# An early-fusion transformer kernel: both attentions' projections in rounded and rest parts, with the low-rank factors multiplied once in the setup

**Trace summary.** How to read it: one execution, slowest core, us unless ns; L and a number is a source line. 1 busy time by engine, 2 the same in 40 slices (tenths; PEclk the granted TensorE clock), 3 DMA queues, 4 the chain that set the end, 5 groups by cost and what they waited for, 6 DMA issues and landing times. The chain is left out here.

```text
span 4594.5 us, 77772 instructions
## 1 busy us (share of the span) xinstructions
PE 4277.7 (93%) x26706; PEld 3303.2 (72%) x26706; DVE 2864.9 (62%) x8055; ACT 2257.5 (49%) x5154; POOL 2361.8 (51%) x2439
## 2 busy tenths in 40 slices
PE   2799999999999999999999999999999699999999
PEld 1566666766666666666666667666666489999999
DVE  4476777777777767676767677676775333333333
ACT  1455555555555555555555555555554233333333
POOL 2345555555555555555555555555553245555555
PEclk8799999999999999999999999999999799999999
DMA  8500000000000000000000000000000022222221
GB/s 161 93 8 10 16 9 12 9 12 10 11 11 11 11 11 13 8 13 10 15 11 13 9 12 9 12 9 12 11 9 9 16 70 48 64 74 64 72 63 21
DMA packets 158998, 122.08 MB, mean 27 GB/s; under 512 B 63807, under 2 KB 150358, under 8 KB 158614
## 3 DMA queue, kind: packets, MB, share of 16 engines
q1 hardware_dynamic: 123990, 80.19, 8.1%
q0 software_dynamic: 34624, 36.92, 3.1%
HBM read 76.75 MB, written 74.58 MB: 33 GB/s over the span
## 5 line engine op out<-in xcount | busy, mean ns | idle before, releaser
L760 ACT ACTIVATE probs<-bank_a 128x384 f32<-128x384 f32 (+2 forms) x1728 | 692.0, 453 | 671.0 <-PE bank_a L857 425.8
L1104 DVE TENSOR_REDUCE neg_max<-bank_v 128x1 f32<-128x352 f32 (+3 forms) x1728 | 777.2, 491 | 198.2 <-PE bank_v L832 107.0
L652 POOL TENSOR_SCALAR gate_tanh<-gate_tanh 128x384 f32<-128x384 f32 x320 | 382.2, 1195 | 679.9 <-ACT gate_tanh L777 677.1
L832 PE MATMUL bank_v<-heads_t 50*128 50x352 f32 (+4 forms) x1728 | 402.0, 401 | 77.3 <-DVE neg_max L1104 55.0
L875 PE MATMUL bank_o<-probs,v 128*32 128x384 f32 (+3 forms) x3456 | 441.6, 481 | 4.0 <-ACT sums_t L765 0.3
L832 PEld LDWEIGHTS bank_v<-heads_t 50*128 50x128 f32 (+1 forms) x1728 | 215.1, 194 | 301.3 <-DVE neg_max L1104 142.7
L857 PE MATMUL bank_a<-heads_t 50*128 50x384 f32 (+3 forms) x1728 | 388.2, 386 | 45.3 <-ACT probs L760 38.7
L619 POOL TENSOR_TENSOR rstd<-ve,pow_half 128x3 f32<-128x3 f32 x128 | 113.8, 889 | 578.0 <-DVE ve L1043 576.0
L1406 POOL DMA_INDIRECT out_tokens<-res,token x232 | 230.9, 995 | 331.8 <-DVE res L1592 281.8
L983 PE MATMUL bank_a<-ffn_x,w_ffn 128*128 128x384 f32 x1600 | 389.9, 377 | 0.0
L992 PE MATMUL bank_v<-w_down,hid 128*128 128x192 f32 x1920 | 365.2, 342 | 3.1 <-DVE h_y L1260 1.4
(11 more groups left out here) (227 smaller groups left out, 8934.2 us busy)
## 6 DMA issues: line engine op xcount, KB each, us to landing
xs_dram<-zeros SPq DMA_DIRECT2D x29, 780.0 KB, 19.4
rows<-xs_dram SPq DMA_DIRECT2D x232, 96.0 KB
out_tokens<-h_z SPq DMA_DIRECT2D x32, 288.0 KB, 2.3
rows<-xs_dram SPq DMA_DIRECT2D x232, 33.5 KB
raw<-in_w SPq DMA_DIRECT2D x8, 512.0 KB, 3.9
raw<-in_w SPq DMA_DIRECT2D x16, 256.0 KB, 5.2
sofar<-out_tokens,token POOLq DMA_INDIRECT x232
out_tokens<-res,token POOLq DMA_INDIRECT x232
```

What stands on the lines that cost most here:

```text
L652: step(pool.tensor_scalar(gate_tanh[:, m, :], gate_tanh[:, m, :], 1.0, None, ALU.add))
L760: act.activation(probs[:, n % NPROBS, i, lo:T], empty("score", k, g, kt, i)[:, lo:T], ACT.Exp, scale=DHS[k] ** -0.5).then_inc(a_free, 1)
L832: mm = pe.matmul(bank[:, 0:keys], heads_t[k][r:r + rows, b, tile[t]], heads_t[k][r:r + rows, 6 + b, 0:keys], start=True, stop=(k == 0))
L1104: dve.tensor_reduce(neg_max[k][g % 2][:, t, at:at + 1], bank[:, 0:keys], AX.X, ALU.max, negate=True).then_inc(v_free, 1)
```

**Timings so far.**

| | us |
|---|---|
| median of 3 runs | 4603.84 |
| lowest and highest | 4586.52, 4605.22 |
| profiled execution | 4596.28 |
| its span, first to last instruction | 4594.5 |
| PE busy | 4277.7 (93%) |
| DVE busy | 2864.9 (62%) |
| ACT busy | 2257.5 (49%) |
| POOL busy | 2361.8 (51%) |
| mean granted TensorE clock | 0.949 |

**Reference program.**

```python
# layer 0 attention: 12 heads of 16, 352 context and 32 latent tokens
q, kv = heads(layernorm(h) @ Wq), heads(layernorm(h) @ Wkv)      # 192x192 each
q, kv = rope(q), rope(kv)
...
# layer 0 FFN: 5 experts, silu(x @ gate) * (x @ up) @ down, top 2
# layer 1 attention: 6 heads of 32, causal, low-rank projections
q = layernorm(h) @ qA @ qB      # qA 192x48, qB 48x192; the same for k and v
# layer 1 FFN: 8 experts of 512, top 2, with a capacity
```

**Modification.** Setup: `w_qkv` is loaded with 128 and 64 rows (the 64 twice), then split into rounded part, rest, and a third block. The low-rank factors are transposed and multiplied on PE (qA x qB and so on), and the 192 x 576 product is split in the same way into `w_1`. SP waits for two memsets instead of four, and POOL drops four memsets. Two more loads are issued.

Per image: unit `xt` 0 and 2 first has ACT copy the last 64 features once more behind the tile's 192. PE then makes two banks with 128-column transposes (four in one, two in the other). ACT writes the rounded parts and DVE the rests into one tile `heads_x`, shared by the streams x and z. Unit `low_rank` is gone. `qk 0` is five float32r matmuls of 384 columns a tile, `qk 1` five of 384 and five of 192. `half_gate` is gone: ACT writes the half gate to `hid`. The `neg_max` tiles of the second attention are 64 columns wide instead of 128. `ORDER` and `ORDER_OF_ONE` are new.

```diff
-ORDER = ("zzwxzyzzzzzyyzzxyzyxzxxzyxzxxzyzzyyzzxyzzxzyxzzxzyzzzzzzzzxxzzxzyzzzxzxzxyzxyxyxxzxxyxxz"
...
+SHIFT_COLS = (P, 64)
...
+ORDER = ("wzzyzzzzyzyxyzzyzxxzxxzyxzxxzxyzyxyzxzzyyyzzzzxzxzzyxzxzyzzzxzxyzzzxzyzxzzzxzzxxzxxyxxzx"
...
-    z = [("carry", 3), ("xt", 2), ("low_rank",), *heads_in_rows(1), *attention(1)]
+    z = [("carry", 3), ("xt", 2), *heads_in_rows(1), *attention(1)]
...
+        elif what == "xt" and at[0] != 3:
+            v += [(r, "xt", *at, i) for i in range(2)]
...
-        elif what == "low_rank":
-            a.append((r, "r_qk",))
-            v.append((r, "r_v",))
...
-        w_qkv = sb("w_qkv", [KH, 2, 2 * D])
+        w_qkv = sb("w_qkv", [P, 3, 2 * D], F32R)
...
+        w_1 = sb("w_1", [P, 3, 3 * D], F32R)
...
-        xt_of = [sb(f"xt{i}", [KH + 1, 2, T]) for i in range(2)]
...
+        heads_x = sb("heads_x", [P, 4, T], F32R)
...
+                dve.wait_ge(left_turned, 2)
...
+                    dve.tensor_copy(w1_left_t[:, i:i + n, D:2 * P], turned[:, :, P:D]).then_inc(left_ready, 1)
+                whole = [(w_qkv[:, n, :], heads_raw[n // 2]) for n in (0, 2)]
+                for to, src in whole:
+                    dve.tensor_copy(to, src).then_inc(heads_split, 1)
...
+                made = [(w_1[:, 0, 0:2 * D], bank_a[2][:, 0:2 * D]), (w_1[:, 0, 2 * D:3 * D], bank_a[1][:, 0:D]),
+                        (w_1[:, 2, 0:2 * D], bank_v[2][:, 0:2 * D]), (w_1[:, 2, 2 * D:3 * D], bank_a[1][:, D:2 * D])]
+                for to, src in made:
+                    dve.tensor_copy(to, src).then_inc(heads_split, 1)
+                dve.wait_ge(heads_split, 6)
+                dve.tensor_tensor(w_qkv[:, 1, :], heads_raw[0], w_qkv[:, 0, :].bitcast(F32), ALU.subtract
+                                  ).then_inc(heads_split, 1)
...
+                for i in range(3):
+                    for k in range(2):
+                        at = (2 * (i % 2) + k) * KH
+                        mm = pe.transpose(bank_a[i // 2][0:RANK, at:at + KH], w1_left[:, i, k, :], ident[0:KH, 0:KH])
+                    if i:
+                        mm.then_inc(left_turned, 1)
+                pe.wait_ge(left_ready, 4)
...
+                        elif what == "xt" and at[0] != 3:
+                            k, = at
+                            if had("w_y"[k], r):
+                                act.wait_ge(xn_ready[k], NT * nth["w_y"[k]][r])
+                            act.activation(xn[k][:, :, D:2 * P], xn[k][:, :, P:D], ACT.Copy).then_inc(twice[k // 2], 1)
+                            use = head_uses.index((r, k // 2))
+                            if use:
+                                r0, k0 = head_uses[use - 1]
+                                act.wait_ge(v_full, V[r0, "qk", k0, NT - 1] + 1)
+                                if k0 == 1:
+                                    act.wait_ge(a_full, A[r0, "v1", NT - 1] + 1)
+                            for i in range(2):
+                                act.wait_ge(v_full, V[r, "xt", k, i] + 1)
+                                act.activation(heads_tiles(i)[:, :, 0:4:2], heads_bank(r, k, i), ACT.Copy
+                                               ).then_inc(heads_high, 1)
...
-                        elif what == "low_rank":
-                            act.activation(r_qk, empty("r_qk")[0:64 + RANK, 0:T], ACT.Copy).then_inc(a_free, 1)
...
-                            act.activation(half_gate[:, m, :], bank[:, 0:T], ACT.Copy, scale=0.5
+                            if e >= 2:
+                                act.wait_ge(v_full, V[r, "down", e - 2, NT - 1] + 1)
+                            elif had("y", r):
+                                act.wait_ge(v_full, V[r - 1, "down", E0 - 1, NT - 1] + 1)
+                            act.activation(hid[:, e % 2, m, :], bank[:, 0:T], ACT.Copy, scale=0.5
...
-                            mm = pe.transpose(bank[:, tile[t]], neg_max[k][g % 2][:, t, :], ident[:])
+                            mm = pe.transpose(bank[0:SHIFT_COLS[k], tile[t]], neg_max[k][g % 2][:, t, :], ident[:])
...
+                                pe.wait_ge(twice[k // 2], nth["xz"[k // 2]][r] + 1)
+                                for t in range(NT):
+                                    if t != 1:
+                                        bank = fill_v("xt", k, t // 2)
+                                    for b in range(2):
+                                        o = (t % 2 * 2 + b) * P
+                                        mm = pe.transpose(bank[:, o:o + P], xn[k][:, t, b * P:(b + 1) * P], ident[:])
+                                    if t:
+                                        mm.then_inc(v_full, 1)
...
                         elif what == "qk":
                             k, t = at
+                            emptied_v("xt", 2 * k, 1)
                             if k == 0:
-                                halves_ready("xt", 0)
-                                project(fill_v("qk", 0, t)[:, 0:2 * D], xt[0], tile[t], w_qkv, slice(0, 2 * D), 0
-                                        ).then_inc(v_full, 1)
+                                bank = fill_v("qk", 0, t)
+                                for n, (xb, wb) in enumerate(products):
+                                    mm = pe.matmul(bank[:, 0:2 * D], heads_x[:, xb, tile[t]], w_qkv[:, wb, :],
+                                                   start=(n == 0), stop=(n == len(products) - 1))
+                                mm.then_inc(v_full, 1)
                             else:
-                                emptied_a("r_qk")
-                                emptied_v("r_v")
-                                pe.matmul(fill_v("qk", 1, t)[:, 0:2 * D], r_qk[:, tile[t]], w_b[:], start=True,
-                                          stop=True).then_inc(v_full, 1)
-                                pe.matmul(fill_a("v1", t)[:, 0:D], r_v[:, tile[t]], w_vb[:], start=True, stop=True
-                                          ).then_inc(a_full, 1)
+                                for bank, cols, full in ((fill_v("qk", 1, t), slice(0, 2 * D), v_full),
+                                                         (fill_a("v1", t), slice(2 * D, 3 * D), a_full)):
+                                    for n, (xb, wb) in enumerate(products):
+                                        mm = pe.matmul(bank[:, 0:cols.stop - cols.start], heads_x[:, xb, tile[t]],
+                                                       w_1[:, wb, cols], start=(n == 0), stop=(n == len(products) - 1))
+                                    mm.then_inc(full, 1)
...
+                        elif what == "xt" and at[0] != 3:
+                            k, = at
+                            for i in range(2):
+                                dve.wait_ge(heads_high, 2 * head_uses.index((r, k // 2)) + i + 1)
+                                dve.tensor_tensor(heads_tiles(i)[:, :, 1:4:2], heads_bank(r, k, i),
+                                                  heads_tiles(i)[:, :, 0:4:2].bitcast(F32), ALU.subtract
+                                                  ).then_inc(v_free, 1)
```

More of the change, by code:

```diff
@@ L288, in token_stages @@
         heads_t = [sb(f"heads_t{k}", [P, 12, T], F32R) for k in range(2)]
-        neg_max = [[sb(f"neg_max{k}_{i}", [P, NT, P]) for i in range(2)] for k in range(2)]
+        neg_max = [[sb(f"neg_max{k}_{i}", [P, NT, SHIFT_COLS[k]]) for i in range(2)] for k in range(2)]
         identr = sb("identr", [P, P], F32R)
@@ L362, in token_stages @@
                hid[:].rearrange("p a m n -> p (a m n)")[:, 0:n_gate + 8]]
+        free = probs[:].rearrange("p a t n -> p (a t n)")[:, n_gate + 8:]
+        heads_raw = [free[:, i * 2 * D:(i + 1) * 2 * D] for i in range(2)]
+        w1_left = free[0:KH, 4 * D:4 * D + 6 * RANK].rearrange("p (i k n) -> p i k n", i=3, k=2)
+        w1_right, w1_left_t = (sums_t[1 - i][:].rearrange("p a n -> p (a n)")[0:RANK, 0:3 * n].rearrange(
+            "p (i n) -> p i n", i=3) for i, n in enumerate((D, 2 * P)))
         ffn_cols = (slice(0, n_gate + 8), slice(n_gate + 8, 2 * n_gate + 8))
@@ L395, in _ @@
             def _(pool):
-                pool.memset(w_a[:], 0.0).then_inc(set_p, 1)
-                pool.memset(w_b[:], 0.0).then_inc(set_p, 1)
                 for i in range(2):
                     pool.memset(raw[i][:, router_cols], 0.0).then_inc(set_p, 1)
-                for i in range(2):
-                    pool.memset(xt_of[i][:], 1.0).then_inc(set_p, 1)
                 pool.memset(att_t[:], 1.0).then_inc(set_p, 1)
@@ L474, in _ @@
             def _(pe):
+                pe.wait_ge(ident_ready, 1)
+                pe.wait_ge(loaded, 16 * len(loads))
+                for i in range(3):
[5 more added lines that the diff above has]
+                pe.wait_ge(left_ready, 4)
+                for bank, at, i, half, last in (
+                        (bank_a[2], 0, 0, 0, 0), (bank_a[2], D, 1, 0, 1), (bank_v[2], 0, 0, 1, 0), (bank_v[2], D, 1, 1, 1),
```

(24 more changed lines are left out.)

59 lines of the change are left out of this document (33 added, 26 removed).

**Predicted.** PE was taken as the bound, busy 95% of the steady stretch. From 4596 us, 115 less PE work, 22 new waits and 2 setup gave 4505 profiled, forecast as 4508, range 4462 to 4562.

**Effect.** Faster: a run takes 1.6% less time than it did.

The median of four runs is 4519.95 us (4507.02 to 4525.26) against 4597.76 for the kernel before, run beside it: a ratio of 0.9836 with a 95% interval of 0.9818 to 0.9853. The medians lie 78 us apart, where the forecast stood 96 under the median shown and 88 under the profiled execution. The profiled execution took 4522.09 us and spans 4520.3, 74 less than before's 4594.5.

The account below looks back on a forecast made before the run.

Parts of the forecast that it names:

- PE work: Projections of x and z: cheaper float32r matmuls and no low_rank take 115 us (100 to 133) off PE over 32 images.
- Rivals 3 and 4: PE's projections: weight loads in the open, about 4630 us (chance 0.04); 192-column matmuls at float32 pace, 4611 us (0.05).
- Items at nothing: PE's xt transposes and narrower neg_max transposes, costed at nothing with 5 us either way; half gate in hid, also nothing.
- the setup +2 (0 to 5): Setup: DVE's idle 6.5 us about holds its twelve added instructions; two loads and two hand-overs add 2 us.
- Net +22 us (-20 to +60): PE's new waits: 32 us over about 15 passes, less 10 us of old waits that go.
- Start of a pass +1.0: Before z's transposes: ACT's copy, 0.45 us, and a missing score unit, 0.55, lengthen PE's 1.08 us wait by 1.0.
- Middle +0.5: Middle of a pass: group, which sums waits for, stands on ACT behind the rounded parts, adding 0.5 us.
- x's two places covered, 0: x's two places in a pass: two blocks units of 1.05 us each in front cover the chain, no new wait.
- All of PE's waits on the maxima could shift: Whole new ORDER: PE's waits for maxima, 55 us before, could shift; given as reason for wide bounds.
- rival 5: At qk 1 0 and qk 0 0: shared tile serializes the streams, 157 us of open chains, 4640 us, slower; chance 0.05.
- rival 1: All engines in the new order: more stalls than counted, 1.5 us more an image, 4556 us; chance 0.15.
- rival 2: z's chain without low_rank: fewer stalls, PE's waits for maxima halve, 4466 us; chance 0.15.

Follow-up runs that it names:

- neg64_only: Kernel before with only the neg_max tiles of the second attention 64 columns wide instead of 128: 4598.57 against 4591.47 us.
- before_new: Kernel before with the new ORDER, low_rank put directly behind each xt 2, all projections in float32: 4653.56 us, ratio 1.0131.
- order_old: Changed kernel with the order of before, without low_rank letters and x's xt moved behind z's last projection: 4654.45 us, ratio 1.0140.
- x_new: Kernel before with x's projection in rounded parts, z's float32 with low_rank, narrow maxima, half gate in hid, new order: 4673.78 us, ratio 1.0167.
- twice_dve: Changed kernel with DVE writing the doubled 64 columns beside its normalization, instead of a copy on ACT: 4594.28 us, ratio 0.9998 to before.
- less_work: Changed kernel with three of five products in both projections, rest x rounded and rounded x rest left out: 4543.87 us, ratio 0.9892 to before.
- x_only: Kernel before with x's projection in rounded parts, narrow maxima and half gate in hid; z's low_rank and old order kept: 4638.26 us, ratio 1.0101.
- filler: Changed kernel with ten unused matmuls (about 1.8 us) added at z's xt in even passes: 4528.95 us, ratio 0.9852 to before.

**Why the prediction was right, and which step failed.**

**PE work.** Forecast 115 us less (100 to 133); 117.5 in the groups, and 109 by distances at the full clock (32 images x (3.93 - 2.88 + 6.86 - 4.50)). Prices held: a `qk 0` tile costs 0.96 us (taken: 0.92, bounds 0.88 to 0.98), five of 192 columns 0.54 (taken: 0.55). Both are medians of the distance between starts in the steady stretch. Judging the narrow matmul by the 8-column row, not by the slope, was right. Rivals 3 and 4 are gone: at the full clock nothing took 1.35 or 1.6 us. The Trainium skill's four passes for float32 ("FP8 and Floating Point Precision", TensorE Precision Notes) had given an estimate of 105, a little under the 109 to 117.5 measured. The rule of the Trainium skill that a load overlaps only when the row group differs ("TensorE: Matmul & The Clock Gate", Part 3, The mechanism) is not borne out by `qk` either: the stationary token tile changes with every matmul, all have 128 rows, and five still take 0.96 us. The same section of the Trainium skill also lets a load into a background weight buffer run ahead; with that the trace agrees.

**Items at nothing.** The narrower maxima bring nothing (neg64_only). Of the half gate in `hid`, L897 waits 11.6 us for DVE's `hid`; before_new has 15.7 of it with the old buffer and order_old none with the new one, so it belongs to the order. For the setup +2 (0 to 5) was forecast: PE's transposes of the first image begin at 65.68 us instead of 60.95, +4.7. neg64_only, with the setup of before, has 63.08, so about half of that may be scatter.

**The step that failed: "Net +22 us (-20 to +60)".** PE's idle time in the steady stretch grew by 78, past the bound of 60 that the text had set for itself. By its parts:
- "Start of a pass +1.0": the wait is 2.4 us instead of 2.1. Both banks of the new `xt` are bank_v, so PE waits also for DVE's `att`, which stands behind `xn_y`, behind POOL's scatters. 2.42 against 1.08, over 15 passes, is 20 us. The wait for `heads_x` in front of `qk 1`, put at 1.0, is 0.60 in the pass shown; L987 has 5.6 us of it in all, in 8 places.
- "Middle +0.5": this stood for `sums` waiting for `group`, and PE does wait 0.61 there. But before_new has that wait as often (34 times, 17 before), so the order makes it and not ACT's rounded parts. The 0.57 that z's transposes wait for ACT's copy in the middle come on top; the sum had nothing for them.
- "x's two places covered, 0": the cover was counted only for `qk 0`. x's transposes themselves wait for the copy, in eleven of fifteen passes, 15.5 us without the first image. From the timeline of PE, z in the middle and x:

```profile
668.80 0.88 PE L971 MATMUL bank_v<-ident,xn_y 128*128 128x128 f32 x6 [0.57 <-ACT xn_y L770]
```
```profile
681.04 0.87 PE L971 MATMUL bank_v<-ident,xn_w 128*128 128x128 f32 x6 [1.10 <-ACT xn_w L770]
```

- "All of PE's waits on the maxima could shift" stood in the text as an uncertainty about zero. They did: maxima +22, `hid` +12 and `sums_t` +10, against -13 on ACT's `probs`, with the same waits in before_new. That is as large as the item in front of z's transposes, +31.5 in all (53.3 against 21.8).

What the step got wrong in kind is the order. It was taken as a mere carrier of the change, with bounds of both signs. Order_old shows it as a term of the first size, -141 us on the new projections (from +63 to -78). On the old ones it came out at +58, the place of `low_rank` included. Had the order stayed, the same 115 us of saved work would have ended at +63, past even rival 5's 4640. Rival 5's mechanism was not what did it. Its chains in front of `qk` stay closed: the waits for `heads_x` at L980 and L987 are 10.5 us in order_old and 8.3 in the changed kernel, where it priced 157. Order_old loses on the lower clock, on DVE's banks and on ACT's copy in front of the transposes (`xn_w` 32 times, `xn_y` 17 times).

**What the sum lacked.** A term for the clock. It came out as -22 us here, in favour, and hid a part of the miss: -134 + 82 - 22 = -74. Against the profiled execution the sum was -115 + 22 + 2 = -91: work came out 19 better and the clock 22, idle time 58 worse. That the time lies 12 us from the forecast is therefore partly luck. In five other kernels the clock's term is +47 to +79.

Two slips in the working change nothing: the forecast of 4508 stands 3 us above its own sum, 4505, and the range of 4462 to 4562 a few us off the terms it names (4466, 4566 and 4556).

**Rivals 1 and 2.** The 4520 us lie a quarter of the way from the forecast to rival 1's 4556. Its mechanism, engines that hold each other up in the new order, is there, and in the steady stretch at more than its price (78 us against 22 + 48 = 70); more work saved and the clock made up for it. Nothing of rival 2 was seen: the waits for maxima rose.

**What is open.** Why the two parts hinder each other in the old order and help in the new one is shown only as waits, not tried unit by unit. Why the lower clock comes more often in x_new, twice_dve and less_work is not settled: the total of idle time alone is not it, as x_new has that of before_new. What the half gate in `hid` does by itself, and what before_new would take with `low_rank` in another place, was not run.

**What to carry to other kernels.**

Where all engines walk one hand-made order, an order and the durations in it are one design (here 141 us hung on it): price a change of work in the order in which it will run, and give the order a term of its own. Before trusting a saving, look for each shortened unit at what the next one asks for (a bank, a tile, a copy) and who frees it; faster PE work turned into waits on banks in x_only. Split every span into work, idle and lower clock before naming a cause: twice_dve and less_work look like stalls and are mostly clock.

**What the runs showed of the hardware that was not expected.**

- **Less work, more time at 1.2 GHz.** less_work has 90 us less for PE to do than the changed kernel and 166 us more at the lower clock (591 against 425, by the formula above). Read in windows of 1 us between 1400 and 3000, it has 38 stretches at the lower level, most of 4 us, where the changed kernel has 21. One of them comes back every 208 to 215 us, a pass of `ORDER`, at or right behind z's first transposes.
- **A filled gap moved the lower clock elsewhere.** After a wait of 2.4 us z's six transposes often run at the lower level. Timeline and windows of the changed kernel, then filler's timeline at the start and in the middle of a pass:

```profile
1622.92 1.51 PE L971 MATMUL bank_v<-ident,xn_y 128*128 128x128 f32 x6 [2.43 <-DVE att L1178]
1623.00:1629.00 6.00, 5.91 (x24) 5.43 (x25) 3.53 (x9) 1.52 (x4) 1.01 (x2) 0.52 0.24 36
```
```profile
1634.59 0.88 PE L977 MATMUL bank_v<-ident,xn_y 128*128 128x128 f32 x6 [0.67 <-DVE att L1184]
1736.45 1.54 PE L977 MATMUL bank_v<-ident,xn_y 128*128 128x128 f32 x6 [0.57 <-ACT xn_y L770]
```

  At the start of a pass they take 1.51 us instead of 0.88 in 6 of 15 passes of the changed kernel, in 12 of less_work and in none of filler. But in the middle 1.44 to 1.54 us occur 10 times in filler and 3 times in the changed kernel, and the whole gained nothing. So the wait has a part in where the clock is lower; what sets the total is not shown.
- **A clock record can be missing.** Twelve of the fourteen kernels show a granted clock of 0.52 to 0.63 in the first images. The trace of twice_dve gives 0.98 for the same stretch, and yet its score matmuls last as long. Windows of twice_dve, then its groups by form there, then the changed kernel's:

```profile
95.00:180.00 85.00, 58.35 (x244) 32.42 (x245) 33.77 (x88) 30.01 (x66) 14.89 (x23) 0.98 1.14 171
```
```profile
L894 PE MATMUL bank_v<-heads_t 50*128 50x384 f32 x12 | 4.0, 648 | 8.6 <-DVE neg_max L1167 8.6
```
```profile
L897 PE MATMUL bank_v<-heads_t 50*128 50x384 f32 x11 | 4.0, 646 | 9.6 <-DVE neg_max L1170 9.6
```

  648 ns against 646: PE ran at the lower level in both. A mean clock is to be checked against durations before two kernels are compared by it. The estimate of 95 us for twice_dve and filler is about the difference to the changed kernel and its variants, whose clock is 0.55 on average here and 0.75 between 60 and 95, where these two show 1.00: 0.43 x 2 x 85 + 0.25 x 2 x 35 = 91 us. For twice_dve its other executions, with mean clocks of 0.933 to 0.938 against 0.949, bear it out. Those of filler (0.954 and 0.955 against 0.958) leave open whether its clock term is +4 or some 30 us lower.
- **Narrow float32r matmuls with a new stationary tile each hardly get cheaper.** Five of 192 columns cost 0.54 us and five of 384 cost 0.96; five of 256 had cost 0.59, and five of 8, by fifteen, 0.56. That the load of the stationary tile sets this floor fits the rows, but no run here varies the load alone.
